# Where TensorE stops picking the routing shares: pairs 1 to 8 instead of 1 to 13, and the loads of the others asked for earlier

## The chip, the cores and the metric

One Trainium2 chip, all 8 cores. Each core works on its own two of the 16 sequences and there is no traffic between cores. The metric is device time in microseconds of the slowest core; the profile is of one execution, on the slowest core of it.

## What is computed

A transformer layer: windowed attention (16 heads, a global first token), a layer norm, then a mixture of 64 experts with group-limited top-8 routing plus one shared expert, and a second layer norm. The change lies in the experts. Cut to that:

```python
w_dense = jnp.zeros((T, E), tw.dtype).at[jnp.arange(T)[:, None], tidx].add(tw)
def body(acc, ws):
    wg, wu, wdn, cw = ws
    hmid = jax.nn.silu(x @ wg) * (x @ wu)
    return (acc + cw[:, None] * (hmid @ wdn), None)
y, _ = jax.lax.scan(body, jnp.zeros_like(x), (We_gate, We_up, We_down, w_dense.T))
shared = jax.nn.silu(hidden_states @ Ws_gate) * (hidden_states @ Ws_up) @ Ws_down
```

All 64 experts are computed for all 512 tokens of a core, and `w_dense`, the share of each expert in each token (zero for most), scales the hidden values.

## The kernel before

Experts go in pairs: pair n holds experts 2n-2 and 2n-1 in its 128 hidden rows, pair 0 is the shared expert alone, so there are 33 pairs (0 to 32) of 128 x 512 values (rows x tokens). Numbers are split into a high and a low part. For each pair:

- `gate_up`: TensorE makes gate and up, three matmuls of 512 columns each, six in all. The fourth, the first of up, waits until VectorE has read the up bank of two pairs before (`su_s`).
- `gated`: ScalarE applies silu to gate, into `SG`.
- `gated_up` (L859): VectorE multiplies `SG` with up and keeps the product `SU` in SBUF (tiles that the trace names `Pe` and `PT`).
- `hidden`: VectorE multiplies `SU` with the pair's shares. For pairs 1 to 13 TensorE has spread the shares over the rows of a PSUM bank with one matmul of 512 columns, `share(n)` (in the trace `bank<-wT,table`), and VectorE reads that bank (L879). From pair 14 on the shares come by DMA from a small DRAM tensor into one of five SBUF buffers (`QM` or `spare` in the trace), and VectorE reads that (L883).
- `high_hidden` on ScalarE (`hh`), then the low part `hl`: on VectorE for even pairs (L889), on GpSimd for odd ones (L330).
- `down`: three matmuls of 512 columns on `hh` and `hl`, summed in one bank over the pairs.

ScalarE splits off the high weights `wh` (L434) and GpSimd the low ones `wl` (L323), six pairs ahead. Weights come in chunks of three pairs (L275), double-buffered: chunk c is asked for when `wl` of chunk c-2 is done.

The routing is known late, so `gate_up` runs ahead and `hidden` catches up. Every engine runs its own instruction stream in the order written. The loop index n is a step: in step n TensorE does `gate_up` of pair n, `down` for `weighted(n - 2)`, and `share` for `weighted(n + 1)`; VectorE does the low parts of the even pairs of `weighted(n - 1)`, `hidden` for `weighted(n)`, and `gated_up` of pair n. `weighted(15)` is pairs 9 and 10, `weighted(16)` 11 and 12, and so on, two pairs a step, up to 19 and 20 in step 20, where the catching up ends. From pair 20 on `SU` stays in PSUM (`direct`), one pair a step. Steps below 14 are written out by hand, and hold `share(1)` to `share(8)`.

SyncE's queue holds the stores of the shares to DRAM (L288, one per sequence; the second waits for the routing of the second sequence), the weight chunks and the share loads (L297), in one order. A load of shares m waits for the stores to have landed (`wT_out`) if it is the first, and for `hidden` of pair m-5, which used the same buffer, if m is over `PICKED` + 5.

Of the kernel before, what the change touches and what calls it, by code (L numbers as in the profile page):

```python
# [36 lines left out]
CHUNK = 3  # L37
# [2 lines left out]
LAG = 10  # L40
LEAST_LAG = 0
CATCH_UP = 1
PICKED = 13
ROUTE_STEPS = (3, 6)
EARLY = 6
WARM_UP = 8
# [4 lines left out]
SHARES = 5  # L51
# [25 lines left out]
def weighted(n):  # L77

    def end(n):
        gained = min(max(0, n - LAG) // CATCH_UP, LAG - LEAST_LAG)  # L80
        return max(0, min(NPAIR, n + 1 - LAG + gained))
    return range(end(n - 1), end(n))
# [23 lines left out]
def build(nc, x, wsmall, brows, gbias, wexp, consts, out):  # L106
# [3 lines left out]
    with ctx:  # L110
        def sb(name, shape, dt=f32):
            return ctx.enter_context(nc.sbuf_tensor(name, shape, dt))
# [45 lines left out]
        pick = sb("pick", [P, EXP])  # L158
        table = sb("table", [P, PICKED, F, 2], f32r)

# [103 lines left out]
        @block.sync  # L264
        def _(sp):
            xv = x.rearrange("(b t p) e -> b p t e", t=NT, p=P)
            for b in range(BATCH):
                sp.dma_start(xin[:, b], xv[b]).then_inc(ld_x[b], 16)
            sp.dma_start(cst[:, C_MASK:C_TOK], consts[:, C_MASK:C_TOK]).then_inc(ld_k, 16)
            wv = wexp.rearrange("(c n) p k f -> c p n k f", n=CHUNK)  # L270

            def load_weights(c):
                if c >= 2:
                    sp.wait_ge(wl_s, CHUNK * (c - 1))
                sp.dma_start(wraw[:, c % 2], wv[c]).then_inc(ld_w[c], 16)  # L275


            load_weights(0)
            sp.dma_start(wts[:, W_VC:], wsmall[:, W_VC:]).then_inc(ld_o, 16)
            sp.dma_start(cst[0:4, C_TOK:], consts[0:4, C_TOK:]).then_inc(ld_c, 16)  # L280
            sp.dma_start(brow[:], brows).then_inc(ld_c, 16)
            sp.dma_start(gb[:], gbias.partition_broadcast(P)).then_inc(ld_c, 16)

            def store_shares(b):

                sp.wait_ge(exact_s, b + 1)
                at = slice(SEQ * b, SEQ * (b + 1))
                sp.dma_start(w_dram[:, at], wX[:, at]).then_inc(wT_out, 16)  # L288

            def load_shares(n):  # L290

                if n == PICKED + 1:
                    sp.wait_ge(wT_out, 16 * BATCH)
                if n > PICKED + SHARES:
                    sp.wait_ge(h_s, n - SHARES + 1)
                rows = w_dram[2 * (n - 1):2 * n].unsqueeze(0).broadcast_to((F, 2, TOK))
                sp.dma_start(shares[n % SHARES], rows).then_inc(ld_share[n % SHARES], 16)  # L297

            loaded, asked = 1, PICKED + 1
            for n in range(STEPS):  # L300

                while loaded < NCHUNK and CHUNK * (loaded - 1) <= n + AHEAD:
                    load_weights(loaded)
                    loaded += 1
                for b in range(BATCH):
                    if n == ROUTE_STEPS[b]:
                        store_shares(b)
                if n >= ROUTE_STEPS[-1]:
                    free = min(asked + 2, weighted(n).stop + SHARES, NPAIR)
                    for m in range(asked, free):  # L310
                        load_shares(m)
                    asked = max(asked, free)
            ov = out.rearrange("(h t p) e -> h p t e", t=NT, p=P)
            for half in range(2):
                sp.wait_ge(yo_s, NT * (half + 1))
                sp.dma_start(ov[half], yo[:, NT * half:NT * (half + 1)]).then_inc(st_o, 16)
            sp.wait_ge(st_o, 16 * 2)

        @block.gpsimd
        def _(pool):  # L320
# [12 lines left out]
            def table_rows():  # L333

                pool.wait_ge(picked, 1)
                pairs = pick[:, 0:2 * PICKED].rearrange("p (n e) -> p n e", e=2)
                pool.tensor_copy(table[:], pairs.unsqueeze(2).broadcast_to((P, PICKED, F, 2))).then_inc(table_s, 1)

# [1139 lines left out]
```

## Time and profile before

| what | us |
|---|---|
| median of 3 runs | 123.16 (122.96 to 133.58) |
| the profiled execution, its own time | 122.95 |
| span of its slowest core (core 6) | 121.1 |
| spans of the eight cores | 118.9 to 121.1 |

The profile's page gives busy times, a chain of waits that is followed back from the last instruction, groups of instructions by source line, and DMA issues. Times in it are counted from the start of the span. Between the execution's own time and the span of its slowest core lie 1.85 us that belong to no engine.

### The profile page before, as it was taken

The page shows a single profiled execution, that of the slowest core. Times are in us where ns is not written, and L with a number is a line of the kernel's source. Part 1 is how long each engine was busy: PE and PEld are TensorE (multiplying, and loading weights), DVE is VectorE, ACT ScalarE, POOL GpSimd, SP SyncE. Part 2 cuts the span into 40 slices and gives each one's busy share as a digit, 9 for nine tenths or more (in the row PEclk, how much of TensorE's full clock was granted, in tenths as well). Part 3 has the DMA queues.
Part 4 walks back from the last instruction along what each step waited for, and adds up shares of the span by engine and source line. Part 5 has one row for each costly group of instructions (what it writes and reads, how often), then busy time and mean ns, then how long its engine had stood idle before and what let it go on. Part 6 is the DMA issues. An engine that isn't in the chain of part 4 may idle for free.

```text
span 121.1 us, 2338 instructions; the slowest of 8 cores (118.9 to 121.1 us)
## 1 busy us (share of the span) xinstructions
PE 112.7 (93%) x758; PEld 88.2 (73%) x760; DVE 93.8 (77%) x248; ACT 75.8 (63%) x162; POOL 72.3 (60%) x79
## 2 busy tenths in 40 slices
PE   6799999899989999999999999999999999999930
PEld 2285966759768989588687788888888877888920
DVE  0027499897868899999699988789995877977782
ACT  2416759967967875486789766776575768362100
POOL 8425656949024629418489977798895586514040
PEclk9999999999999999999999999999999999999996
DMA  3883414000700001525242239659559753310002
GB/s 96 148 246 102 145 44 157 0 0 1 196 9 0 0 0 16 184 32 185 51 168 96 99 99 299 238 149 274 151 152 190 255 155 106 121 60 0 0 0 87
DMA packets 9276, 13.05 MB, mean 108 GB/s; under 512 B 808, under 2 KB 6832, under 8 KB 9264
## 3 DMA queue, kind: packets, MB, share of 16 engines
q1 hardware_dynamic: 8832, 12.49, 35.8%
q10 hardware_dynamic: 432, 0.41, 1.7%
q8 instruction: 6, 0.10, 0.3%
q14 instruction: 6, 0.05, 0.2%
HBM read 12.50 MB, written 0.39 MB: 106 GB/s over the span
## 4 chain that ended last, share of the span: by engine, by line
PE 69%; DVE 12%; issue 5%; POOL 5%; DMA 4%; ACT 2%; POOLq 1%; SPq 0%; DVEq 0%
PE bank L1081 65%; DMA xin<-in_x 4%; POOL Pe L344 3%; DVE negm L675 2%; DVE Pe L859 2%; PE bank L1280 2%; DVE PT L859 1%; ACT Pe L464 1%; DVE wscaled L806 1%; POOL wl L323 1%; PE bank L1183 1%; DVE ca L841 1%; PE bank L1127 1%; POOLq L110 1%; POOL rstd L361 1%
## 5 line engine op out<-in xcount | busy, mean ns | idle before, releaser
L323 POOL TENSOR_TENSOR wl<-wraw,wh 128x384 fp32r<-128x384 f32 x33 | 34.7, 1065 | 11.9 <-ACT wh L434 11.8
L525 ACT ACTIVATE SG<-bank 128x512 f32<-128x512 f32 (+1 forms) x39 | 20.7, 532 | 15.9 <-PE bank L1081 14.9
L1081 PE MATMUL bank<-x1Th,wh 128*128 128x512 f32 (+1 forms) x78 | 28.8, 369 | 0.3 <-issue 0.2
L1081 PE MATMUL bank<-x1Th,wl 128*128 128x512 f32 (+1 forms) x78 | 28.1, 360 | 0.0
L1081 PE MATMUL bank<-x1Tl,wh 128*128 128x512 f32 (+1 forms) x78 | 28.0, 359 | 0.0
L330 POOL TENSOR_TENSOR hl<-PT,hh 128x512 fp32r<-128x512 f32 x15 | 20.4, 1357 | 8.8 <-ACT hh L532 8.7
L1081 PEld LDWEIGHTS bank<-x1Th,wh 128*128 128x128 f32 x78 | 14.7, 188 | 3.5 <-DVE PT L859 0.6
L1081 PEld LDWEIGHTS bank<-x1Th,wl 128*128 128x128 f32 x78 | 14.7, 188 | 2.4
L434 ACT ACTIVATE wh<-wraw 128x384 fp32r<-128x384 f32 x33 | 16.4, 516 | 0.0
L1081 PEld LDWEIGHTS bank<-x1Tl,wh 128*128 128x128 f32 x78 | 14.7, 188 | 2.2
L859 DVE TENSOR_TENSOR bank<-SG,bank 128x512 f32<-128x512 f32 x13 | 9.0, 695 | 4.9 <-PE bank L1081 4.0
L889 DVE TENSOR_TENSOR hl<-bank,hh 128x512 fp32r<-128x512 f32 x15 | 10.3, 686 | 2.4 <-ACT hh L532 2.1
L1081 PE MATMUL bank<-hl,wh 128*128 128x512 f32 x30 | 11.9, 398 | 0.1
L532 ACT ACTIVATE hh<-PT 128x512 fp32r<-128x512 f32 x15 | 9.4, 629 | 4.1 <-DVE PT L883 1.5
L1081 PE MATMUL bank<-hh,wh 128*128 128x512 f32 x30 | 11.9, 396 | 0.0
L1081 PE MATMUL bank<-hh,wl 128*128 128x512 f32 x30 | 11.9, 396 | 0.0
L532 ACT ACTIVATE hh<-bank 128x512 fp32r<-128x512 f32 x15 | 8.9, 596 | 1.8 <-DVE bank L883 1.6
L344 POOL TENSOR_TENSOR Pe<-Pe,prec 128x512 f32<-128x512 f32 x7 | 7.2, 1043 | 4.0 <-DVE prec L681 4.0
L859 DVE TENSOR_TENSOR Pe<-SG,bank 128x256 f32<-128x256 f32 (+1 forms) x16 | 8.7, 548 | 0.4
L1081 PE MATMUL bank<-cold 128*128 128x512 bf16 x16 | 6.3, 514 | 1.1 <-POOL cold L363 1.1
L1081 PEld LDWEIGHTS bank<-hl,wh 128*128 128x128 f32 x30 | 5.6, 188 | 2.2 <-DVE hl L889 0.6
L675 DVE TENSOR_REDUCE negm<-bank 128x8 fp32r<-128x512 f32 x8 | 5.0, 682 | 2.4 <-PE bank L1081 2.4
(157 smaller groups left out, 198.6 us busy)
## 6 DMA issues: line engine op xcount, KB each, us to landing
wraw<-in_wexp SPq DMA_DIRECT2D x11, 576.0 KB, 4.6
spare<-shares SPq DMA_DIRECT2D x11, 256.0 KB, 3.4
QM<-shares SPq DMA_DIRECT2D x8, 256.0 KB, 3.8
xin<-in_x SPq DMA_DIRECT2D x2, 128.0 KB, 3.7
out<-xin SPq DMA_DIRECT2D x2, 128.0 KB, 1.9
wts<-in_wsmall SPq DMA_DIRECT2D x1, 224.0 KB, 8.7
wts<-in_wsmall ACTq DMA_DIRECT2D x1, 192.0 KB, 6.6
wts<-in_wsmall ACTq DMA_DIRECT2D x1, 131.0 KB, 4.8
```

Of the source, the lines that this page charges most:

```text
L110: with ctx:
L323: pool.tensor_tensor(wl[:, n % WRING], wraw[:, n // CHUNK % 2, n % CHUNK], wh[:, n % WRING].bitcast(f32), ALU.subtract).then_inc(wl_s, 1)
L330: pool.tensor_tensor(hl[:, n % RING], H[:, n % RING], hh[:, n % RING].bitcast(f32), ALU.subtract).then_inc(hl_s[1], 1)
L344: pool.tensor_tensor(probs, probs, prec[:, 2 * p + s].unsqueeze(2).broadcast_to((P, NB, KW)), ALU.mult).then_inc(probs_s, 1)
L434: act.activation(wh[:, n % WRING], wraw[:, n // CHUNK % 2, n % CHUNK], ACT.Copy).then_inc(wh_s, 1)
L525: act.activation(SG[:, i % 2, toks], G_bk[i % 2][:, toks], ACT.Silu).then_inc(sg_s, 1)
L532: act.activation(hh[:, n % RING], made, ACT.Copy).then_inc(hh_s, 1)
L675: dve.tensor_reduce(negm[:, 2 * p + s], SC_bk[p][s][:].rearrange("p (n k) -> p n k", k=KW), AX.X, ALU.max, negate=True).then_inc(smax, 1)
L859: dve.tensor_tensor(made[:, toks], SG[:, i % 2, toks], U_bk[i % 2][:, toks], ALU.mult).then_inc(su_s, 1)
L889: dve.tensor_tensor(hl[:, n % RING], H_bk[n % 3][:], hh[:, n % RING].bitcast(f32), ALU.subtract).then_inc(hl_s[0], 1)
L1081: return pe.matmul(o, a, b_, start=first, stop=last)
L1280: last = pe.matmul(Y2_ps[t], H[:, n % RING, P * t:P * (t + 1)], wraw[:, n // CHUNK % 2, n % CHUNK, 2], start=False, stop=n == NPAIR - 1, s ...
```

## The change

`PICKED` goes from 13 to 8. TensorE no longer makes the shares of pairs 9 to 13; VectorE takes them from SBUF as it does from pair 14 on. SyncE asks for these five in step 9 (`ROUTE_STEPS[-1] + CHUNK`), behind the second store and one weight chunk.

```diff
-PICKED = 13
+PICKED = 8
 ROUTE_STEPS = (3, 6)
@@
                 for b in range(BATCH):
                     if n == ROUTE_STEPS[b]:
                         store_shares(b)
-                if n >= ROUTE_STEPS[-1]:
+                if n == ROUTE_STEPS[-1] + CHUNK:
+                    for m in range(asked, asked + SHARES):
+                        load_shares(m)
+                    asked += SHARES
+                if n > ROUTE_STEPS[-1] + CHUNK:
                     free = min(asked + 2, weighted(n).stop + SHARES, NPAIR)
                     for m in range(asked, free):
                         load_shares(m)
```

SyncE's queue, from the second store of the shares (`shares<-QM`) on; `wraw` is a weight chunk, `spare` and `QM` are the share buffers. Before:

```order
L288 DMA shares<-QM 64x256 [waits exact_s]
L275 DMA wraw<-in_wexp 128x3x384 [waits wl_s] x3
L297 DMA spare<-shares 128x1x512 [waits wT_out]
L297 DMA QM<-shares 128x1x512 x2
L297 DMA spare<-shares 128x1x512 x2
L297 DMA spare<-shares 128x1x512 [waits h_s]
L275 DMA wraw<-in_wexp 128x3x384 [waits wl_s]
```

The same stretch with the change:

```order
L288 DMA shares<-QM 64x256 [waits exact_s]
L275 DMA wraw<-in_wexp 128x3x384 [waits wl_s]
L297 DMA spare<-shares 128x1x512 [waits wT_out]
L297 DMA QM<-shares 128x1x512 x2
L297 DMA spare<-shares 128x1x512 x2
L275 DMA wraw<-in_wexp 128x3x384 [waits wl_s] x2
L297 DMA spare<-shares 128x1x512 [waits h_s]
L297 DMA QM<-shares 128x1x512 [waits h_s] x2
L297 DMA spare<-shares 128x1x512 [waits h_s] x3
L275 DMA wraw<-in_wexp 128x3x384 [waits wl_s]
```

Five share loads, of pairs 9 to 13, now stand between the chunk of pairs 18 to 20 and that of pairs 21 to 23, and the loads of pairs 14 to 18 wait for `h_s`, a `hidden` that frees their buffer.

TensorE at the end of step 14 and the start of step 15, before:

```order
L1081 MATMUL bank<-hh,wh 128x512 [waits hh_s]
L1081 MATMUL bank<-hh,wl 128x512
L1081 MATMUL bank<-hl,wh 128x512 [waits hl_even]
L1081 MATMUL bank<-wT,table 128x512 [waits hl_even,h_s]
L1081 MATMUL bank<-wT,table 128x512 [waits h_s]
L1081 MATMUL bank<-x1Th,wh 128x512 [waits sg_s,x1T_lo,wl_s]
```

With the change:

```order
L1085 MATMUL bank<-hh,wh 128x512 [waits hh_s]
L1085 MATMUL bank<-hh,wl 128x512
L1085 MATMUL bank<-hl,wh 128x512 [waits hl_even]
L1085 MATMUL bank<-x1Th,wh 128x512 [waits sg_s,x1T_lo,wl_s]
L1085 MATMUL bank<-x1Tl,wh 128x512
```

The two `wT,table` matmuls (shares of pairs 9 and 10) are gone between `down` of pair 4 and `gate_up` of pair 15; two more go a step later and one in the step after that.

VectorE in step 15, before (`hl`, `hidden` of pairs 9 and 10, `gated_up`):

```order
L889 TENSOR_TENSOR hl<-bank,hh 128x512 [waits y_ps,hh_s]
L879 TENSOR_TENSOR PT<-Pe,bank 128x512 [waits share_ps,hl_odd,su_s]
L879 TENSOR_TENSOR bank<-Pe,bank 128x512 [waits hl_even,share_ps,h_s,su_s]
L859 TENSOR_TENSOR PT<-SG,bank 128x512 [waits h_s,up_ps,sg_s]
L889 TENSOR_TENSOR hl<-bank,hh 128x512 [waits y_ps,hh_s]
```

With the change:

```order
L893 TENSOR_TENSOR hl<-bank,hh 128x512 [waits y_ps,hh_s]
L887 TENSOR_TENSOR PT<-Pe,spare 128x512 [waits ld_share4,hl_odd,su_s]
L887 TENSOR_TENSOR bank<-Pe,QM 128x512 [waits hl_even,ld_share0,h_s,su_s]
L863 TENSOR_TENSOR PT<-SG,bank 128x512 [waits h_s,up_ps,sg_s]
L893 TENSOR_TENSOR hl<-bank,hh 128x512 [waits y_ps,hh_s]
```

The number of VectorE's instructions and their order stay; the two products read `spare` and `QM`, in SBUF, where they read a PSUM bank.

## Rows read from the trace of the kernel before

**Rows 1.** The page, busy time of the engines: us, share of the span, instructions.

```profile
PE 112.7 (93%) x758; PEld 88.2 (73%) x760; DVE 93.8 (77%) x248; ACT 75.8 (63%) x162; POOL 72.3 (60%) x79
```

**Rows 2.** Chain of waits in order of time: start, us, what.

```profile
58.25 54.79 PE bank L1081 x233
```

**Rows 3.** TensorE's groups from 58 to 91 us, the matmuls that pick shares.

```profile
L1081 PE MATMUL bank<-wT,table 128*128 128x512 f32 x13 | 4.1, 393 | 0.0
```

**Rows 4.** Timeline of TensorE: start, us, engine, line, operation, tiles.

```profile
69.05 0.63 PE L1081 MATMUL bank<-wT,table 128*128 128x512 f32 x2
...
69.51 0.39 PE L1081 MATMUL bank<-x1Th,wh 128*128 128x512 f32 x1
...
84.84 0.40 PE L1081 MATMUL bank<-x1Th,wh 128*128 128x512 f32 x1
...
87.62 0.40 PE L1081 MATMUL bank<-x1Th,wh 128*128 128x512 f32 x1
```

**Rows 5.** Timeline of VectorE, steps 15 to 20 in part.

```profile
69.94 0.69 DVE L889 TENSOR_TENSOR hl<-bank,hh 128x512 fp32r<-128x512 f32 x1
70.55 0.68 DVE L879 TENSOR_TENSOR PT<-Pe,bank 128x512 f32<-128x512 f32 x1
...
73.19 0.69 DVE L889 TENSOR_TENSOR hl<-bank,hh 128x512 fp32r<-128x512 f32 x1 [0.77 <-ACT hh L532]
...
77.64 0.69 DVE L883 TENSOR_TENSOR bank<-Pe,spare 128x512 f32<-128x512 f32 x1
...
80.06 0.96 DVE L883 TENSOR_TENSOR PT<-PT,QM 128x512 f32<-128x512 f32 x1
80.95 1.51 DVE L883 TENSOR_TENSOR bank<-PT,QM 128x512 f32<-128x512 f32 x1
82.37 0.67 DVE L859 TENSOR_TENSOR PT<-SG,bank 128x512 f32<-128x512 f32 x1
...
83.73 0.68 DVE L883 TENSOR_TENSOR PT<-PT,spare 128x512 f32<-128x512 f32 x1
84.33 1.52 DVE L883 TENSOR_TENSOR bank<-PT,spare 128x512 f32<-128x512 f32 x1
85.76 0.68 DVE L859 TENSOR_TENSOR Pe<-SG,bank 128x512 f32<-128x512 f32 x1
...
88.44 0.70 DVE L883 TENSOR_TENSOR bank<-bank,QM 128x512 f32<-128x512 f32 x1
```

**Rows 6.** Timeline of GpSimd in the same steps.

```profile
69.59 1.31 POOL L330 TENSOR_TENSOR hl<-PT,hh 128x512 fp32r<-128x512 f32 x1
71.50 1.02 POOL L323 TENSOR_TENSOR wl<-wraw,wh 128x384 fp32r<-128x384 f32 x1 [0.60 <-ACT wh L434]
...
79.17 1.30 POOL L330 TENSOR_TENSOR hl<-PT,hh 128x512 fp32r<-128x512 f32 x1
80.55 1.34 POOL L323 TENSOR_TENSOR wl<-wraw,wh 128x384 fp32r<-128x384 f32 x1
81.86 1.75 POOL L330 TENSOR_TENSOR hl<-PT,hh 128x512 fp32r<-128x512 f32 x1
```

**Rows 7.** Timeline of SyncE's queue: start, us to issue.

```profile
58.08 0.48 SPq L288 DMA_DIRECT2D shares<-QM  x1
58.60 0.59 SPq L275 DMA_DIRECT2D wraw<-in_wexp  x1
...
64.21 0.37 SPq L275 DMA_DIRECT2D wraw<-in_wexp  x1
...
69.66 0.37 SPq L275 DMA_DIRECT2D wraw<-in_wexp  x1
```

**Rows 8.** All DMAs of the tensor of shares, stores and loads.

```profile
DMA to landing us min/median/max: 2.0/3.4/6.1
```

**Rows 9.** DMA issues around 89.7 us: KB each, us from issue to landing.

```profile
wraw<-in_wexp SPq DMA_DIRECT2D x1, 576.0 KB, 6.4
```

**Rows 10.** Timeline of ScalarE, high weights of pair 21.

```profile
70.91 0.52 ACT L434 ACTIVATE wh<-wraw 128x384 fp32r<-128x384 f32 x1
```

## The prediction, made before the changed kernel had run

> **What bounds the kernel now.** First the busy times: TensorE works for 93% of the span, VectorE for 77%, GpSimd for 60% [rows 1]. A share over the whole span says little of one stage, so next comes the chain of waits: from 58.25 us it lies on TensorE for 54.79 us without leaving it, 233 matmuls in a row [rows 2], 0.235 us apart. All that the change touches after the stores lies in this stretch, so there a matmul less is time less, as long as nobody makes TensorE wait. Then the timelines of the engines that feed it, for how late each may be. In step 16 VectorE still sits idle for 0.77 us before the low part of pair 10 [rows 5]; it is waiting for work that TensorE paces. From step 18 it has no such idle time, and its steps are longer than TensorE's.
>
> **What is removed.** Thirteen matmuls pick shares, and none of them waited [rows 3]. Their 393 ns each overlap their neighbours; what one takes from the stream is the distance between starts. Two of them start at 69.05 and the next matmul at 69.51 [rows 4], so 0.23 us each. Five go: 5 x 0.232 = 1.16 us less on TensorE, all of it in steps 14 to 16. On GpSimd the table that they read shrinks, at the start of the kernel, far off the chain. I cost that at nothing.
>
> **What is added on VectorE.** The five products of pairs 9 to 13 read their shares from SBUF instead of PSUM. Reading a PSUM bank they take 0.68 us [rows 5]. With both inputs in SBUF, which pairs 14 to 18 show already, there are three prices [rows 5]: 0.69 (pair 14), 0.96 (pair 15) and 1.51 and 1.52 (pairs 16 and 18). What sorts them is GpSimd [rows 6]. Pair 15 asks at 80.06 while GpSimd is busy until 80.47, and ends at 81.02, some 0.55 us after that. GpSimd's next instruction, shown from 80.55, takes 1.34 instead of 1.02 us and ends at 81.89; pair 16, asked at 80.95, ends at 82.46, again 0.57 us later; and GpSimd's `hl` from 81.86 takes 1.75 instead of 1.30. The two take turns: whoever comes second waits for the other's whole instruction, and the even product of each step comes second.
>
> The Trainium skill (SBUF — State Buffer, "Who interferes with whom") states this as a rule: a VectorE instruction with two SBUF inputs and a GpSimd instruction that reads SBUF exclude each other for the whole instruction, by issue order. The rows above agree to about 0.1 us. By this rule the change is no free exchange; without it the sum would stop at the 1.16 us.
>
> So the five products cost, above 0.68 each, between nothing (all as pair 14) and 0.28 + 0.83 per step (all as pairs 15 and 16). I place them one by one:
>
> - Step 15. Pair 9 asks at 70.55 while GpSimd's `hl` from 69.59 runs until 70.90 [rows 5, 6]: the case of pair 15. Pair 10 then follows as pair 16 did. From pair 15's start to the `gated_up` behind it were 82.37 - 80.06 = 2.31 us; so `gated_up` of pair 15 starts at 70.55 + 2.31 = 72.86.
> - Steps 16 to 19. The idle 0.77 us are used up, so VectorE runs without a gap, each step as the one from 82.37 to 85.76: 3.39 us, with the odd product at 0.68 (pair 17) and the even one at 1.52 (pair 18). `gated_up` of pair 19 starts at 72.86 + 4 x 3.39 = 86.42, before it was 85.76: 0.66 us later.
> - TensorE's step has 12 matmuls and takes 87.62 - 84.84 = 2.78 us [rows 4], so VectorE, 3.39, now falls behind in five steps instead of two, and TensorE, which is also 1.16 us early, catches up with it.
>
> **Where that ends.** The fourth matmul of `gate_up` for pair n waits for `gated_up` of pair n-2. For pair 20 it came at 84.84, now it could at 83.68, and is released at 72.86 + 3 x 3.39 + 0.68 = 83.71: a wait of 0.03. For pair 21 it came at 87.62, now it could at 86.46, and is released at 86.42 + 0.68 = 87.10: with the 0.03 before it already spent, a further 0.6. For pair 22 it also waits for `hidden` of pair 20; TensorE would be there at 87.10 + 2.78 = 89.88, and the product ends at 88.44 + 0.70 + 0.66 = 89.80: no wait. Behind that, `SU` lies in PSUM, no product has two SBUF inputs, and VectorE gains on TensorE again. TensorE loses 0.64 us of its 1.16 to this new wait, I round up to 0.68 for a release latency of a few hundredths. **Net: 1.16 - 0.68 = 0.48 us less.**
>
> **What moves on SyncE's queue.** The second store is issued at 58.08 and the chunk of pairs 18 to 20 at 58.60 [rows 7], unchanged and ahead of the loads. The first new load waits for that store; DMAs on the shares' tensor land after 2.0 (the stores), 3.4 (median) to 6.1 us [rows 8], so it is issued near 60.2. Five of them at 0.5 to 0.7 us of issue each end near 63.4, before the next chunk's own wait ends at 64.21 [rows 7]: nothing queued behind is issued later. Shares of pair 9 land by 60.2 + 6.1 = 66.3 and are wanted at 70.55: 4 us to spare. What the loads may delay is the chunk at 64.21, for pairs 21 to 23, with up to 1.3 MB ahead of it. The slowest chunk of the trace, with share loads around it, took 6.4 us [rows 9]: 70.6, against `wh` of pair 21 at 70.91 before [rows 10] and near 70.45 now, where 0.46 us of matmuls are gone ahead of it. At worst 0.15 us late, and ScalarE has slack there. I cost it at nothing. Loads of pairs 14 to 18, issued before from 70.08 on, now wait for the `hidden` five pairs back; pair 14's goes at about 71.5, lands by 77.6 even at 6.1 us, and is wanted 82.37 - 80.95 = 1.42 us before `gated_up` of pair 17, so at 72.86 + 2 x 3.39 - 1.42 = 78.22. Later pairs have 2.5 steps of 3.39 us for a load of 3.4 to 6.1.
>
> **The sum.** Profiled execution: 122.95 - 0.48 = 122.47. The three runs have a median of 123.16, 0.21 above it; taken from there it is 122.68. I say 122.6 us, 0.4% less. About 2% of the time, 2.5 us, is what a measurement of this kernel tells from no change; this is far inside it. The likeliest case spans 122.0 to 123.0.
>
> **The rivals.**
>
> - *TensorE gives back all of it.* If the products find GpSimd idle, as pair 14 did (0.69 us), VectorE's step is four instructions 0.6 us apart (69.94 to 70.55 [rows 5]), 2.4 us, under the 2.78 of TensorE, and no wait appears: 123.1 - 1.16 = 121.9. Against it: GpSimd's work in a step, 1.02 + 1.30, lies exactly around these products. Chance 0.12.
> - *The turns cost more: slower.* If the odd product also waits in each step, as pair 15 did, a step is 3.39 + 0.28 = 3.67 us; `gated_up` of pair 19 ends at 72.86 + 4 x 3.67 + 0.68 = 88.22, TensorE loses 1.76, and about 0.3 more before pair 22: a loss of 0.9, 124.0. It turns from gain to loss where the wait reaches 1.16 us, at a step of (87.62 - 0.68 - 72.86) / 4 = 3.52 us, only 0.13 above the measured one. For it: that closeness. Against it: with VectorE gapless, the odd product (pair 17, in the measured step) found GpSimd idle, since GpSimd waits for ScalarE there. Chance 0.22.
> - *The DMAs collide.* Five loads in 3 us ahead of a weight chunk, early, on all eight cores at once. If the chunk of pairs 21 to 23 landed 4 us later than its 6.4, ScalarE's queue would hold the `hh` of pairs 9 and 10 behind it, VectorE and then TensorE: with a slack of 1 to 2 us that is some 2.5 us lost, 125.5. It decides from a landing time of about 8 us. The Trainium skill (DMA: Bandwidth & Descriptors, "Queues, rings and completion order") says that each DMA engine takes its descriptors in ring order, so the chunk does stand behind the loads; no row here shows that by itself. Chance 0.04.
> - *The change does not do what it says*: the earlier loads serve only the five pairs moved; every later load is issued later than before, not earlier. If only the moves of VectorE's waits count and TensorE's gap lands elsewhere, the time is as before, 123.1. Chance 0.07, inside the forecast's range but for its cause.
>
> The forecast itself has 0.55. From these cases: faster by over 2% 0.01, within 2% 0.95, slower by over 2% 0.04. The range, 121.8 to 124.1, takes in the first two rivals.
>
> **What the profile after would show.** No `wT,table` matmul behind pair 8's, and the next `gate_up` 0.46 us earlier. Products of pairs 10, 12 and 14 at about 1.5 us, and GpSimd's instructions in these steps at 1.2 and 1.75. VectorE without idle time before `hl` in steps 16 to 18, its steps 3.4 us. A gap on TensorE's stream of about 0.6 us near 86.5, before the fourth matmul of `gate_up` of pair 21, and none later. Loads of shares from about 60.2, and the weight chunk of 64.21 landing by 70. Wrong would be: products at 0.69 (gain 1.16), gaps before pair 20 too (a loss), or ScalarE waiting for a DMA at `wh` of pair 21.

## The result: about 1% slower, outside the range

Six runs of the changed kernel have a median of 124.48 us (123.52 to 132.22), six of the kernel before 122.99 (121.98 to 133.58). The ratio is 1.0106, with a 95% interval of 1.006 to 1.0152: 1.3 us more, where 0.5 us less was forecast. Every ratio in this document leaves out the slow executions, those with some cores at a lower clock or over 1.5% above the same kernel's fastest: four of the changed kernel's six are left (median 123.65 us), and only six of the twelve of "changed, last chunk earlier" below, whose twelve together have a median 0.8% above that of before. The profiled execution of the changed kernel took 125.58 us. Its slowest core, 6, had a mean granted clock of 0.975, so the rows below are of its core 3 (span 121.0 us, clock 0.992), except where another core is named. Core 3 of before had 119.2 us at 0.993.

The busy times of the slowest core (6), as [rows 1]:

```profile
PE 112.6 (91%) x755; PEld 86.6 (70%) x755; DVE 95.1 (77%) x248; ACT 75.0 (61%) x162; POOL 72.6 (59%) x79
```

TensorE does fewer instructions (on core 3, 755 where there were 760) and is busy for a smaller share of a longer span; VectorE is busy for 1.3 us more. Core 3's matmuls that pick shares, as [rows 3], are eight:

```profile
L1085 PE MATMUL bank<-wT,table 128*128 128x512 f32 x8 | 2.5, 393 | 0.0
```

The chain of waits has changed. Before it held one unbroken piece of TensorE [rows 2]; on core 3 now two long pieces are left of it, one of 8 matmuls at its start and one of 61 at its end:

```profile
56.67 2.13 PE bank L1085 x8
...
98.25 14.46 PE bank L1085 x61
```

What lies between shows on TensorE's timeline, as [rows 4]. It has three waits that the profile marks; start, us, and in brackets the idle time and who ended it:

```profile
82.76 0.50 PE L1085 MATMUL bank<-x1Th,wh 128*128 128x512 f32 x1 [0.35 <-DVE PT L863]
...
86.15 0.50 PE L1085 MATMUL bank<-x1Th,wh 128*128 128x512 f32 x1 [0.35 <-DVE Pe L863]
...
98.25 0.50 PE L1085 MATMUL bank<-hl,wh 128*128 128x512 f32 x1 [0.63 <-POOL hl L334]
```

Two are the fourth matmuls of `gate_up` for pairs 20 and 21, waiting for `gated_up`; the forecast had 0.03 us for the first and 0.6 for the second. The third is a `down`, twelve microseconds later, where neither TensorE's nor VectorE's instructions were changed. (The bracket counts from the modelled end of the matmul before; from start to start, against the usual 0.23 us, the three lose 0.51, 0.51 and 0.79 us. With 0.11 us more behind each wait and two small ones of 0.07 and 0.20, about 2.5 us are lost in all. Take off the 1.16 us of the five matmuls and the 1.37 us are left by which core 3 is slower from `hl` to the output rows than core 3 of before, 55.89 against 54.52.)

The path of the third wait, from ScalarE over GpSimd:

```profile
96.23 0.62 ACT L536 ACTIVATE hh<-PT 128x512 fp32r<-128x512 f32 x1
...
96.92 1.28 POOL L334 TENSOR_TENSOR hl<-PT,hh 128x512 fp32r<-128x512 f32 x1 [2.67 <-ACT hh L536]
```

That `hh` stands on ScalarE right behind the high weights of pair 30, which are shown below.

VectorE of core 3, as [rows 5], pairs 9 to 12 and the `gated_up` of pairs 15, 16, 18 and 19:

```profile
68.97 0.90 DVE L887 TENSOR_TENSOR PT<-Pe,spare 128x512 f32<-128x512 f32 x1
69.79 0.69 DVE L887 TENSOR_TENSOR bank<-Pe,QM 128x512 f32<-128x512 f32 x1
70.39 0.68 DVE L863 TENSOR_TENSOR PT<-SG,bank 128x512 f32<-128x512 f32 x1
72.05 0.69 DVE L893 TENSOR_TENSOR hl<-bank,hh 128x512 fp32r<-128x512 f32 x1 [0.98 <-ACT hh L536]
72.66 1.25 DVE L887 TENSOR_TENSOR PT<-Pe,QM 128x512 f32<-128x512 f32 x1
73.83 1.51 DVE L887 TENSOR_TENSOR bank<-Pe,spare 128x512 f32<-128x512 f32 x1
75.26 0.67 DVE L863 TENSOR_TENSOR PT<-SG,bank 128x512 f32<-128x512 f32 x1
...
82.04 0.67 DVE L863 TENSOR_TENSOR PT<-SG,bank 128x512 f32<-128x512 f32 x1
...
85.42 0.68 DVE L863 TENSOR_TENSOR Pe<-SG,bank 128x512 f32<-128x512 f32 x1
```

The steps from pair 16 on are 3.39 us as expected, but VectorE still sat idle for 0.98 us in step 16, and the prices there came in another order: 0.69 for pair 10, 1.25 for pair 11. Who held it up is ScalarE, as [rows 10], and the second long wait of the kernel is of the same kind. ScalarE of core 3, high weights of pair 21 and of pair 30:

```profile
70.48 0.53 ACT L438 ACTIVATE wh<-wraw 128x384 fp32r<-128x384 f32 x1 [1.51 <-DMA wraw<-in_wexp]
...
95.80 0.53 ACT L438 ACTIVATE wh<-wraw 128x384 fp32r<-128x384 f32 x1 [1.09 <-DMA wraw<-in_wexp]
```

Both wait for a weight chunk. GpSimd, as [rows 6], gets the low weights of pair 21 as late, which is why its instructions meet VectorE's at other points:

```profile
71.09 1.01 POOL L327 TENSOR_TENSOR wl<-wraw,wh 128x384 fp32r<-128x384 f32 x1 [1.77 <-ACT wh L438]
```

On all eight cores ScalarE waits for the chunk of pairs 21 to 23 (0.9 to 2.0 us) and for the last one, pairs 30 to 32 (0.6 to 2.5 us). The first, issued at 62.65 on core 3, took 7.8 us to land, as [rows 9], and 7.2 to 8.3 over the eight cores; the same chunk took 3.9 us on core 3 of before, 3.8 to 4.5 over the eight:

```profile
wraw<-in_wexp SPq DMA_DIRECT2D x1, 576.0 KB, 7.8
```

SyncE's queue of core 3, as [rows 7], at the last chunk: a share load, the chunk, the next share load. Ahead of them, VectorE's product of pair 20:

```profile
88.11 0.70 DVE L887 TENSOR_TENSOR bank<-bank,QM 128x512 f32<-128x512 f32 x1
...
88.83 0.51 SPq L297 DMA_DIRECT2D QM<-shares  x1
89.39 0.58 SPq L275 DMA_DIRECT2D wraw<-in_wexp  x1
90.15 2.42 SPq L297 DMA_DIRECT2D QM<-shares  x1
```

The share load at 88.83 (pair 25) is released by the product of pair 20, which ends at 88.81; the chunk stands behind it. Counted from the `hl` matmul at which TensorE's stretch begins (56.67 here, 58.25 before), the chunk is issued 32.72 us in. On the profiled core of before it was 89.72 - 58.25 = 31.47. It is asked for 1.25 us later, for a TensorE that has 1.16 us less to do. Over the eight cores it is 0.7 to 1.8 us later (before, all eight lie between 31.45 and 31.48). There is the candidate that the prediction does not name. How much room it had is on core 6 of before: the chunk issued at 89.72 took 6.4 us [rows 9] and landed at 96.12, and ScalarE used it at 96.11:

```profile
96.11 0.53 ACT L434 ACTIVATE wh<-wraw 128x384 fp32r<-128x384 f32 x1
```

Cores 0 and 2 of before waited for it already, 0.52 and 0.87 us.

### The profile page after: what moved, and what is told of

Its sections match the earlier page's. It is cut to its first block, busy times and chain, and to the rows that moved or that the text cites. A ratio compares the mean times of both kernels' runs of the same rounds, so it can differ in the third digit from the quotient of the medians.

```text
span 123.7 us, 2332 instructions; the slowest of 8 cores (119.3 to 123.7 us)
## 1 busy us (share of the span) xinstructions
PE 112.6 (91%) x755; PEld 86.6 (70%) x755; DVE 95.1 (77%) x248; ACT 75.0 (61%) x162; POOL 72.6 (59%) x79
## 4 chain that ended last, share of the span: by engine, by line
PE 38%; DVE 21%; DMA 16%; issue 8%; POOL 7%; ACT 4%; DVEq 1%; SPq 1%; POOLq 1%; ACTq 0%
PE bank L1085 34%; DMA wraw<-in_wexp 13%; DVE bank L887 5%; ACT hh L536 4%; DMA xin<-in_x 4%; POOL Pe L348 2%; DVE PT L887 2%; POOL hl L334 2%; DVE negm L679 2%; DVE Pe L863 2%; PE bank L1284 2%; POOL wl L327 2%; DVE PT L863 1%; PE bank L1131 1%; DVE wscaled L810 1%
## 5 line engine op out<-in xcount | busy, mean ns | idle before, releaser
L1085 PE MATMUL bank<-x1Th,wh 128*128 128x512 f32 (+1 forms) x78 | 29.4, 377 | 1.0 <-DVE PT L863 0.5
L334 POOL TENSOR_TENSOR hl<-PT,hh 128x512 fp32r<-128x512 f32 x15 | 21.1, 1410 | 11.8 <-ACT hh L536 11.8
L1085 PEld LDWEIGHTS bank<-hh,wh 128*128 128x128 f32 x30 | 5.8, 192 | 3.2 <-ACT hh L536 1.9
```

What stands on the lines that cost most here:

```text
L334: pool.tensor_tensor(hl[:, n % RING], H[:, n % RING], hh[:, n % RING].bitcast(f32), ALU.subtract).then_inc(hl_s[1], 1)
L1085: return pe.matmul(o, a, b_, start=first, stop=last)
```

## The experiments

Since the slowest of eight cores, with starts up to 2 us apart, sets each time, a second measure stands beside the ratio: **TensorE's stretch**, from that `hl` matmul to the first matmul of the output rows (L1274 in before), median of the eight cores of the profiled execution. Before it is 54.51 us; the changed kernel has 55.95, 1.44 more. It is the median of one execution and has no interval, and the ratios come from several sets of executions, each with its own of before; so a difference of two ratios whose intervals overlap is read together with the stretch.

| kernel | ratio to before, 95% interval | stretch, us | against before |
|---|---|---|---|
| changed kernel | 1.0106 (1.0060 to 1.0152) | 55.95 | +1.44 |
| matmuls left out only | 0.9909 (0.9858 to 0.9961) | 53.93 | -0.58 |
| SBUF factor only | 1.0005 (0.9948 to 1.0063) | 54.91 | +0.40 |
| both of these | 1.0072 (1.0016 to 1.0128) | 55.10 | +0.59 |
| five loads only | 1.0026 (0.9975 to 1.0078) | 54.53 | +0.02 |
| changed, last chunk earlier | 1.0027 (0.9986 to 1.0068) | 55.16 | +0.65 |
| changed, both chunks earlier | 0.9951 (0.9915 to 0.9986) | 54.24 | -0.27 |
| before, last chunk earlier | 0.9971 (0.9943 to 0.9998) | 54.50 | -0.01 |
| odd pairs by load | 0.9913 (0.9881 to 0.9945) | 53.82 | -0.69 |
| matmuls and SBUF factor, last chunk earlier | 0.9935 (0.9901 to 0.9969) | 54.05 | -0.46 |

The theories at this point: VectorE and GpSimd taking turns (T); the chunk of pairs 21 to 23 pushed back by the five loads (C1); the last chunk held on SyncE's queue behind a load that waits for VectorE (C2).

**One part at a time.** Only the matmuls (the cuts in this section leave out the lines that adapt the waits):

```diff
-                    if 0 < m <= PICKED:
+                    if 0 < m <= PICKED - 5:
                         share(m)
```

> Only TensorE's part of the change: the five matmuls that pick the shares of pairs 9 to 13 are left out, VectorE still multiplies these pairs with the PSUM bank as it stands (so the shares of these five pairs are wrong), the loads and their order are those of before. If TensorE alone sets the end, the time falls by 5 x 0.232 = 1.16 us (0.94%) and TensorE's chain from 58 us stays without a gap. Rival: the last weight chunk (pairs 30 to 32), which before landed just as ScalarE wanted it (96.1 us), does not come earlier, and TensorE waits there: then 0.3 to 0.6 us remain of the gain, with ScalarE idle before the high weights of pair 30.

The ratio is 0.9909, 1.1 us less, and on a core where nothing is late the stretch is one piece again; the chain of core 1:

```profile
56.79 53.52 PE bank L1081 x228
```

228 matmuls in 53.52 us, 1.11 us under the 54.63 of the same core before. On six of eight cores, though, TensorE loses 0.3 us or more at 96 to 98 us, and ScalarE waits for the last chunk on five. Core 3 has the longest such wait:

```profile
94.81 0.53 ACT L434 ACTIVATE wh<-wraw 128x384 fp32r<-128x384 f32 x1 [1.24 <-DMA wraw<-in_wexp]
```

The chunk is issued 30.60 us into the stretch here, 0.87 us earlier than before, and TensorE is 1.16 us ahead. So a quicker TensorE alone already runs into the last chunk. The gain of the slowest core hardly suffers, the median core keeps half of it.

Only the second factor in SBUF:

```diff
-                    dve.tensor_tensor(made, SU[n % SU_RING], H_bk[n % 3][:], ALU.mult).then_inc(h_s, 1)
+                    by = x1Tf if n > PICKED - 5 else H_bk[n % 3][:]
+                    dve.tensor_tensor(made, SU[n % SU_RING], by, ALU.mult).then_inc(h_s, 1)
```

> Only VectorE's part: all 13 matmuls stay, but the products of pairs 9 to 13 take their second factor from a tile in SBUF (the layer norm's output, so the shares of these five pairs are wrong); loads as before. If GpSimd and VectorE take turns, the products of pairs 10, 12 take 1.5 us and gated_up of pair 19 comes 0.6 us later. With only TensorE's own margin counted (1.18 us before pair 21) the time stays, within 0.2 us. If the last weight chunk counts, whose issue stands behind a share load that waits for the product of pair 20, it is issued 0.6 us later and the time grows by 0.4 to 0.7 us.

No change of the time that can be told (1.0005), and no gap before pair 21 on any core. But four cores wait 0.48 to 1.62 us for the last chunk, and their stretches are 0.5 to 1.7 us longer than the 54.5 of three others (the eighth waits 0.15 and has 54.75). The chunk is issued at 31.9, 0.4 us later than before. C2 appears again, here because VectorE is later.

Both together, no load moved:

> TensorE's and VectorE's parts together, without any load moved: five matmuls left out, pairs 9 to 13 take their factor from the same SBUF tile (shares of these pairs wrong), DMAs as before. By the prediction's sum 0.5 us less than before, with one wait on TensorE of 0.6 us at pair 21. If the last chunk counts, no gain or up to 0.5 us more than before. What is missing to the changed kernel (1.3 us over before) is then what the moved loads cost at the chunk of pairs 21 to 23.

1.0072, slower, where the prediction's sum alone says 0.5 us faster. Every core has the gap forecast, 0.49 to 0.53 us before pair 21, and seven of them lose more behind the last chunk, up to 1.4 us; it is issued at 32.07, 0.60 us later than before. By the ratio two thirds of the loss of the changed kernel are here without one byte more of DMA, by the stretch two fifths (0.59 of 1.44).

Only the five loads, in the kernel before, unused:

```diff
+                if n == ROUTE_STEPS[-1] + CHUNK:
+                    sp.wait_ge(wT_out, 16 * BATCH)
+                    for m in range(PICKED - 4, PICKED + 1):
+                        rows = w_dram[2 * (m - 1):2 * m].unsqueeze(0).broadcast_to((F, 2, TOK))
+                        sp.dma_start(shares[m % SHARES], rows).then_inc(ld_share[m % SHARES], 16)
```

> Only SyncE's part: the kernel before with five extra share loads (1.3 MB) asked for where the change asks for them, into the same buffers, unused; nothing else changes. The chunk of pairs 21 to 23 then lands after 7 to 8 us instead of 4.3 and ScalarE waits for it by 0.5 to 2 us. If VectorE's slack there (0.77 us a step) covers it, the time stays within 0.3 us; if the collision is the main cost, it grows by 0.5 to 1.5 us.

C1 is real and costs nothing by itself that the ratio or the stretch shows. The chunk lands after 6.8 to 8.3 us, and ScalarE waits for it on seven cores. On core 2 the chunk takes 7.9 us, ScalarE waits 1.09 us for it, VectorE 1.25 us for ScalarE, and the stretch is 54.52; ScalarE of that core:

```profile
70.66 0.52 ACT L441 ACTIVATE wh<-wraw 128x384 fp32r<-128x384 f32 x1 [1.09 <-DMA wraw<-in_wexp]
```

**Taking the chunks out of the way.** The last chunk is asked for one step earlier, ahead of the loads of pairs 24 and 25:

```diff
-                while loaded < NCHUNK and CHUNK * (loaded - 1) <= n + AHEAD:
+                while loaded < NCHUNK and CHUNK * (loaded - 1) <= n + AHEAD + (loaded == NCHUNK - 1):
```

> The changed kernel with the last weight chunk (pairs 30 to 32) asked for one step earlier, so ahead of the share loads of pairs 24 and 25 on SyncE's queue. Theory: that chunk, held behind a load that waits for the product of pair 20, is what turned the gain into a loss. Then TensorE's gaps at 96 to 99 us (0.8 to 2.4 us on the cores of the changed kernel) are gone, those at pairs 20 and 21 (0.5 to 1.0 us) stay, and the time is 0.1 to 0.6 us below the kernel before. Rival, the turns and the late chunk of pairs 21 to 23 are the whole loss: the time stays about 1 us above before.

The loss falls from 1.06% to 0.27%, on six executions and with an interval that holds no change but overlaps that of the changed kernel. The stretch falls by 0.79 us, from 1.44 over before to 0.65, and the wait for the last chunk is left on two cores; this carries the reading. The gain forecast does not appear: gaps of up to half a microsecond before pairs 20 and 21, on most cores before pair 19, and on core 4 from pair 18 on remain. The next run bears out the reason: C1 costs VectorE its time in step 16, and T lets it make up none. Core 4:

```profile
78.66 0.51 PE L1085 MATMUL bank<-x1Th,wh 128*128 128x512 f32 x1 [0.23 <-DVE PT L863]
82.05 0.50 PE L1085 MATMUL bank<-x1Th,wh 128*128 128x512 f32 x1 [0.33 <-DVE PT L863]
85.44 0.50 PE L1085 MATMUL bank<-x1Th,wh 128*128 128x512 f32 x1 [0.35 <-DVE PT L863]
88.83 0.50 PE L1085 MATMUL bank<-x1Th,wh 128*128 128x512 f32 x1 [0.35 <-DVE Pe L863]
```

The waits are 3.39 us apart: TensorE runs at VectorE's step. Now also the loads of pairs 11 to 13 behind the chunk of pairs 21 to 23:

```diff
-                if n == ROUTE_STEPS[-1] + CHUNK:
-                    for m in range(asked, asked + SHARES):
-                        load_shares(m)
-                    asked += SHARES
+                for step, upto in ((ROUTE_STEPS[-1] + CHUNK, 11), (ROUTE_STEPS[-1] + 2 * CHUNK, 14)):
+                    if n == step:
+                        for m in range(asked, upto):
+                            load_shares(m)
+                        asked = upto
```

> As the last, and the share loads of pairs 11 to 13 put behind the chunk of pairs 21 to 23, so that two of the five loads stand ahead of it, not five. ScalarE's wait for that chunk (0.9 to 2.0 us) falls under 0.5 us, TensorE's gap before pair 20 (0.2 to 0.5 us) goes, the one before pair 21 (0.5 us, the turns of VectorE and GpSimd) stays: 0.5 to 0.7 us below the kernel before, which is the prediction's sum with both chunks out of the way.

0.9951, below before, and a stretch 0.92 us under that of the last run. On five cores the gap before pair 20 is 0.11 us or less; the one before pair 21 stays on all eight at 0.5 us. C1 is not gone: the chunk still lands after 5.2 to 7.6 us with two loads ahead of it and three behind, and four cores wait 0.7 to 1.3 us, where under 0.5 was expected.

Two cores still have a gap between 97 and 101 us, and these have another cause, on core 5 beside a wait of 0.5 us for the last chunk. Asking for the last chunk first makes the share loads behind it late, and VectorE waits for one of them, by 0.2 to 1.4 us on six cores of the last run and by 1.1 to 2.1 on three of this one. On core 7, where ScalarE waits for no chunk:

```profile
96.60 0.70 DVE L888 TENSOR_TENSOR bank<-bank,spare 128x512 f32<-128x512 f32 x1 [1.40 <-DMA spare<-shares]
...
99.27 0.50 PE L1086 MATMUL bank<-hl,wh 128*128 128x512 f32 x1 [0.20 <-DVE hl L894]
```

The control, the last chunk earlier in the kernel before:

> Control: the kernel before with the last weight chunk asked for one step earlier and nothing else. Two of its eight cores had a gap of 0.5 to 0.8 us at 97 us, the slowest one none: 0 to 0.4 us less. If it gains 1 us or more, the new order alone and not its meeting with the change explains the run of the changed kernel with it.

0.9971, and the stretch of the median core is that of before. What it takes away are the gaps of the few cores that had them. So the new place of the chunk is worth 0.3% by itself and nothing on the median core, but 0.79 us there in the changed kernel. The chunk is issued at 30.46 instead of 31.47: the queue had held it for 1.0 us even before.

The prediction's sum by itself, both parts without the loads and with the last chunk earlier:

> The prediction's own sum by itself: five matmuls left out, pairs 9 to 13 take their factor from a tile in SBUF (their shares are wrong), no share load added, and the last weight chunk asked for one step earlier so that it cannot be late. Without both DMA effects TensorE should have one gap, 0.5 us before pair 21, and the time be 0.5 to 0.7 us below the kernel before (ratio 0.994 to 0.996), where the same kernel with the last chunk in its old place was 0.7% above. If the time stays above before, something else than the last chunk turned the gain around.

0.9935, just below the 0.994 to 0.996 expected; the same kernel with the chunk in its old place had 1.0072, and the two intervals do not touch. The stretches are 54.05 and 55.10. Each core has one gap of about 0.50 us before pair 21 (core 1 another of 0.23 at 99 us, behind a share load that VectorE waited 1.25 us for). Before pair 20 it loses 0.11, and behind the gap 0.11 more, so TensorE gives back 0.70 us of its 1.16 where 0.64 to 0.68 was forecast. The stretch is 0.46 us shorter, against 0.48 forecast; what the time has beyond it is about what the control has. VectorE of core 7, pairs 9 to 12:

```profile
68.35 0.92 DVE L882 TENSOR_TENSOR PT<-Pe,QM 128x512 f32<-128x512 f32 x1
69.19 1.51 DVE L882 TENSOR_TENSOR bank<-Pe,QM 128x512 f32<-128x512 f32 x1
70.62 0.67 DVE L859 TENSOR_TENSOR PT<-SG,bank 128x512 f32<-128x512 f32 x1
71.37 0.69 DVE L892 TENSOR_TENSOR hl<-bank,hh 128x512 fp32r<-128x512 f32 x1
71.98 0.68 DVE L882 TENSOR_TENSOR PT<-Pe,QM 128x512 f32<-128x512 f32 x1
72.58 1.52 DVE L882 TENSOR_TENSOR bank<-Pe,QM 128x512 f32<-128x512 f32 x1
...
84.18 0.68 DVE L859 TENSOR_TENSOR Pe<-SG,bank 128x512 f32<-128x512 f32 x1
```

0.92 and 1.51, then 0.68 and 1.52. Its stretch starts at 56.04, so `gated_up` of pair 19 comes 28.14 us in; the forecast was 86.42 - 58.25 = 28.17.

**A version that beats both.** Only odd pairs leave TensorE, since an even product from SBUF costs 0.83 us more and an odd one little:

```diff
+PICKS = (*range(1, 9), 10, 12)
+LOADED = [n for n in range(1, NPAIR) if n not in PICKS]
-                    if 0 < m <= PICKED:
+                    if m in PICKS:
                         share(m)
-                elif n <= PICKED:
+                elif n in PICKS:
```

with two loads ahead of the chunk of pairs 21 to 23, the others behind it, and the last chunk one step earlier.

> A better split by the theory of turns: only the odd products (0.68 us from SBUF, as they find GpSimd idle) move to loads, the even ones (1.5 us from SBUF) stay on TensorE. TensorE picks pairs 1 to 8, 10 and 12; loads of pairs 9 and 11 come before and of 13 to 15 behind the chunk of pairs 21 to 23; the last chunk one step earlier. Three matmuls less, 0.70 us; products of pairs 10 and 12 at 0.69 us; no gap on TensorE from 58 to 113 us. So 0.7 to 0.9 us (0.6 to 0.7%) below the kernel before. Rival: the odd products meet GpSimd's instructions and take 1 us or more; then a gap of 0.3 us or more before pair 21 and less than 0.5 us of gain.

0.9913 (0.9881 to 0.9945), 1.1 us under before. Seven cores still wait 0.2 to 1.3 us for the chunk of pairs 21 to 23, which lands after 6.6 to 7.8 us with only two loads ahead of it, and none has a gap. The chain of core 2, the profile's slowest:

```profile
57.27 54.09 PE bank L1092 x230
```

The stretch is 0.69 us shorter, three matmuls of 0.23. The rest of the gain, 0.4 us, is about what the control gained; that it has the same cause was not tested, as these loads were not run with the last chunk in its old place.

## Why the prediction was wrong

- **Five matmuls are 1.16 us.** Right: 1.11 us on a core where nothing is late.
- **VectorE and GpSimd take turns.** Right, in mechanism and size: products of 0.92, 1.51, 0.68 and 1.52 us, steps of 3.39 us, `gated_up` of pair 19 within 0.03 us, and 0.70 us given back by TensorE against 0.64 to 0.68, where no DMA disturbs it. The Trainium skill's rule (SBUF — State Buffer, "Who interferes with whom") holds in these runs: the even product takes 0.69 us with one input in PSUM and 1.51 with both in SBUF. In the changed kernel itself pairs 10 and 11 came out as 0.69 and 1.25, since GpSimd's low weights of pair 21 were late and met the next product.
- **Where that ends.** What failed is the sentence behind the gap of pair 21, "Behind that, `SU` lies in PSUM, no product has two SBUF inputs, and VectorE gains on TensorE again", with "none later" for the gaps. That VectorE's lateness is handed to SyncE's queue was left out: the share load of pair 25 waits for the product of pair 20, and the last weight chunk stands behind it in order. The prediction walked that queue only as far as the loads of pairs 14 to 18. The row for it was in hand [rows 9]: that chunk took 6.4 us from 89.72, which is 96.1, and was used as an upper bound for another chunk instead of being held against the time at which it was wanted. It had no slack before the change. In the changed kernel it is asked for 0.7 to 1.8 us later, of which 0.60 stand in the kernel without moved loads (issued at 32.07 against 31.47); the rest comes with the loads. Moving it away takes 0.79 us off the stretch there, and it alone turns 0.9935 into 1.0072 where no load is moved.
- **"At worst 0.15 us late ... I cost it at nothing."** This failed as well, in the size and in the cover. Landing was 7.2 to 8.3 us, and ScalarE, which was said to have slack, waited 0.9 to 2.0 us on the eight cores. The bound of 6.4 was no bound: it is not the slowest chunk of the trace (one at the kernel's start took 10.1 us), the same chunk took up to 7.2 us on another core of before, and it had single loads around it where here five stood ahead. Alone the delay costs nothing, as VectorE's idle time in step 16 covers it. But the prediction had already spent that idle time on the turns: with them, the stretch is 0.92 us longer (55.16 against 54.24) and the ratio 1.0027 against 0.9951.
- **The rivals.** The one that had DMAs collide named the right chunk but priced it at 2.5 us, at 4%, and as an accident that would need a landing near 8 us; that landing came. It costs 0.92 us of the stretch, not 2.5. No rival had the last chunk. The turns costing more (step of 3.67 us), at 22%, did not happen.

Not settled: what of a landing comes from standing behind other loads and what from sharing the DMA engines with them. With two loads ahead of the chunk of pairs 21 to 23 instead of five it still took up to 7.8 us. The share loads themselves took longer too (core 6 has a median of 5.0 us against 3.4 [rows 8], the eight cores 3.8 to 5.0 against 3.4 to 4.5). The bytes in flight were not varied by themselves.

## What to carry to other kernels

A queue that works in order hands a delay on to whatever stands behind the waiting entry: when a change makes one engine later, follow every semaphore of that engine into every queue, to the end of the kernel, and hold each landing there against the time it is wanted. A cover can be used once: the loads alone and the turns alone cost nothing that the time shows, together with a faster TensorE they cost 1%. An entry that is moved forward on a queue delays those behind it, and they have to be checked in the same way. And when work is moved between engines, move the instances that meet no contention first: with the last chunk moved forward in both, the three odd pairs gave a stretch 0.69 us shorter, all five pairs 0.27 us.

## What the runs showed of the hardware

How long VectorE's product of two SBUF tiles takes depends on where GpSimd stands. In the changed kernel and the one before it was 0.68 to 0.69 us when GpSimd was idle, 0.86 to 0.96 when a quarter to a third of GpSimd's recorded instruction was left, 1.24 to 1.26 when half of it was, and 1.50 to 1.52 when two thirds to four fifths were: it ends some 0.55 us after GpSimd's instruction. GpSimd's own instruction stretches in the same way (1.02 to between 1.22 and 1.49 us, 1.30 to 1.75). With one input in PSUM the product took 0.67 to 0.70. A 576 KB chunk behind five broadcast loads of 256 KB on the same queue landed after 6.8 to 8.8 us on the cores of three kernels, instead of 3.8 to 4.5 before.

A wait on SyncE's queue held what stood behind it: in the kernel before, the last chunk was issued at 31.47 us of the stretch behind a load that waited for VectorE, and at 30.46 when it stood ahead of that load.
